# First gathers from two heads, another order of work, more identity products, a gate in four operations, an end in four pieces

**Trace summary.** How to read it: one execution, slowest core, us unless ns; L and a number is a source line. 1 busy time by engine, 2 the same in 40 slices (tenths; PEclk the granted TensorE clock), 3 DMA queues, 4 the chain that set the end, 5 groups by cost and what they waited for, 6 DMA issues and landing times.

```text
span 890.8 us, 15493 instructions
## 1 busy us (share of the span) xinstructions
PE 660.8 (74%) x4914; PEld 572.3 (64%) x4914; DVE 645.9 (73%) x2921; ACT 386.0 (43%) x1471; POOL 519.8 (58%) x548
## 2 busy tenths in 40 slices
PE   2877788799688878787887888789867867453227
PEld 1766677568577767766876777668657747353226
DVE  3898956866888997887887788788875765481323
ACT  0001136265346375545655555655452562151235
POOL 0004420000477777777777777777777777777774
PEclk9999999888797899797978888897988677676658
DMA  9999970000133333333333333333333333333332
GB/s 360 414 416 415 409 252 8 1 1 1 56 106 106 103 107 101 106 106 106 103 104 105 104 106 104 102 107 105 101 107 107 104 104 105 105 105 107 106 105 79
DMA packets 35164, 119.07 MB, mean 134 GB/s; under 512 B 8963, under 2 KB 11403, under 8 KB 34699
## 3 DMA queue, kind: packets, MB, share of 16 engines
q0 software_dynamic: 24576, 67.14, 25.8%
q1 hardware_dynamic: 9788, 46.38, 13.0%
q10 hardware_dynamic: 720, 4.57, 1.4%
HBM read 117.01 MB, written 1.05 MB: 133 GB/s over the span
## 4 chain that ended last, share of the span: by engine, by line
POOL 29%; PE 25%; DVE 16%; issue 11%; DMA 9%; ACT 8%; SPq 0%; PEld 0%; POOLq 0%; PEldq 0%; DVEq 0%; ACTq 0%
POOL ring L374 28%; DMA ring<-weight 8%; PE ps L1691 6%; PE ps L1764 4%; PE ps L1659 4%; PE ps L1753 2%; ACT mask_mem L545 2%; PE ps L1622 2%; ACT eqk L470 2%; PE ps L1578 1%; DVE ring L899 1%; PE ps L1743 1%; DVE mask_mem L1117 1%; PE ps L1725 1%; DMA ring<-table,idx_all 1%
## 5 line engine op out<-in xcount | busy, mean ns | idle before, releaser
L374 POOL DMA_INDIRECT ring<-table,idx_all x512 | 493.8, 964 | 270.2 <-issue 153.2
L1764 PE MATMUL ps<-ring,mask_mem 128*128 128x128 f32 x992 | 142.7, 309 | 59.3 <-ACT mask_mem L545 59.2
L545 ACT ACTIVATE mask_mem<-fc_sb,val 128x128 f32<-128x128 f32 x496 | 151.4, 405 | 71.0 <-DVE val L1138 52.9
L1764 PEld LDWEIGHTS ps<-ring,mask_mem 128*128 128x128 f32 x992 | 139.0, 225 | 64.1 <-ACT mask_mem L545 61.1
L1117 DVE SCALAR_TENSOR_TENSOR mask_mem<-ring,q_now 128x128 f32<-128x128 f32 x496 | 111.7, 287 | 82.3 <-DMA ring<-table,idx_all 81.9
L1578 PE MATMUL ps<-ring,x_mem 128*64 128x128 f32 x1248 | 77.7, 281 | 19.1 <-DVE ring L899 16.0
L470 ACT ACTIVATE eqk<-ps,nmax 128x64 f32<-128x64 f32 x256 | 76.3, 340 | 35.0 <-DVE nmax L949 35.0
L1578 PEld LDWEIGHTS ps<-ring,x_mem 128*64 128x64 f32 x1248 | 69.5, 140 | 27.3 <-DVE ring L899 23.2
L1691 PEld LDWEIGHTS ps<-rhs_v,t8t 128*128 128x128 f32 x512 | 69.8, 213 | 25.9 <-issue 14.2
L899 DVE TENSOR_TENSOR ring<-ring,mask_mem 128x1792 f32<-128x1792 f32 (+1 forms) x42 | 77.7, 1888 | 11.2 <-DMA ring<-weight 11.1
L1691 PE MATMUL ps<-rhs_v,t8t 128*128 128x128 f32 (+1 forms) x512 | 73.4, 296 | 16.4 <-DVE t8t L1018 9.2
(11 more groups left out here) (169 smaller groups left out, 1163.3 us busy)
## 6 DMA issues: line engine op xcount, KB each, us to landing
ring<-weight SPq DMA_DIRECT2D x20, 1664.0 KB, 11.1
ring<-table,idx_all POOLq DMA_INDIRECT x512, 2.8
ring<-weight SPq DMA_DIRECT2D x6, 832.0 KB, 9.8
mats<-packed ACTq DMA_DIRECT2D x1, 2820.0 KB, 13.5
mask_mem<-mask SPq DMA_DIRECT2D x1, 2496.0 KB
x_mem<-x_t SPq DMA_DIRECT2D x1, 1248.0 KB
ring<-weight SPq DMA_DIRECT2D x1, 896.0 KB, 9.1
mats<-packed ACTq DMA_DIRECT2D x1, 845.0 KB, 4.7
```

What stands on the lines that cost most here:

```text
L374: pool.indirect_dma_start(out=rows_got[:, s, :], out_offset=None, in_=table, in_offset=bass.IndirectOffsetOnAxis(ap=idx_all[:, t, s:s + 1] ...
L545: last = nc.scalar.activation(diag[:, m % 2, k, :], ident, ACT.Copy, scale=val[:, s:s + 1])
L1764: last = mm(bank(UP, 0, P), diag[:, m % 2, k, :], rows_got[:, s, P:2 * P], start=(s == 0), stop=(s == SLOTS - 1))
```

**Old kernel.**

| | before |
|---|---|
| median of three executions | 891.78 us |
| profiled execution, its own time | 892.56 us |
| its span in the profile | 890.8 us |
| TensorE busy | 660.8 us (74%) |
| VectorE busy | 645.9 us (73%) |
| ScalarE busy | 386.0 us (43%) |
| GpSimd busy | 519.8 us (58%) |
| of it, 512 gathers (line 374) | 493.8 us, 964 ns each |
| mean granted TensorE clock | 0.847 of full speed |

**Reference program.**

```python
h = tok(x)                                   # einsum('bg,egp->bep', x, weight * mask) + bias
h = h + attn(layernorm(h))                   # fast_ff, ffn, fast_ff
h = h + ffn(layernorm(h))

# ffn: product keys
qh = (q_tok @ Wq.T + bq).reshape(-1, H, 2, HALF)
s, idx = top_k(einsum('nhcf,hcef->nhce', qh, keys), 8)
all_scores = s[:, :, 0, :, None] + s[:, :, 1, None, :]
best_s, best_pos = top_k(all_scores.reshape(-1, H, 64), 8)
x = gelu(einsum('nd,nhkd->nhk', q_tok, w_down[indices]))
out = einsum('nhk,nhkd->nd', x * softmax(best_s), w_up[indices])
```

**Change tried.** Heads are searched in pairs: `key_products` and `key_tops` now take both halves of two heads at a time, where they took one half of four. The first index list, and with it the first gathers, covers two heads and 16 slots, where it covered four heads and 32. The query products come in groups of 2, 4 and 2 heads. The group norms of later tiles, and much else, stand at other places in the lists of VectorE, ScalarE and TensorE, in the prologue and in the step. Identity products stand at many more places of TensorE's prologue. The cubic of the gelu takes two operations in place of three, and the gate's first product no longer needs the tanh. The last sixteen slots are worked off as 8, 4, 2 and 2, where they were 8, 4 and 4.

```diff
+PAIR = H // 4
+QUERY_HEADS = ((0, 2), (2, 6), (6, 8))
...
-        PIECES = ((SLOTS - 2 * SP, SLOTS - SP), (SLOTS - SP, SLOTS - SP // 2), (SLOTS - SP // 2, SLOTS))
+        PIECES = ((SLOTS - 2 * SP, SLOTS - SP), (SLOTS - SP, SLOTS - SP // 2), (SLOTS - SP // 2, SLOTS - 2), (SLOTS - 2, SLOTS))
...
-                    if t == 0 and c == CHUNKS // 2:
+                    if t == 0 and c == PAIR * K // CS:
                         pool.wait_ge(idx_ready, 2)
...
             def key_tops(t, n):
-                q = SEARCHED[n]
-                c, lo = q // 2, 4 * (q % 2)
                 dve.wait_ge(scores_ready, at(t, 4, n + 1))
...
-                for i in range(4):
-                    chosen_line.did(v.max(best[:, c, lo + i, :], src[:, P * i:P * (i + 1)]))
+                for i in range(2 * PAIR):
+                    c, h = i // PAIR, PAIR * n + i % PAIR
+                    chosen_line.did(v.max(best[:, c, h, :], src[:, P * i:P * (i + 1)]))
...
             def cube(t, c):
...
-                line.did(v.tensor_tensor(g1[:, slots], xd[:, slots], xd[:, slots], ALU.mult))
+                line.did(v.scalar_tensor_tensor(g1[:, slots], xd[:, slots], 0.044715, xd[:, slots], ALU.mult, ALU.mult))
                 line.settle()
-                line.did(v.tensor_scalar(g2[:, slots], g1[:, slots], 0.044715, 1.0, ALU.mult, ALU.add))
+                v.scalar_tensor_tensor(g3[:, slots], g1[:, slots], 1.0, xd[:, slots], ALU.add, ALU.mult).then_inc(u_ready, 1)
+
+            def gate(t, c):
+
+                line = gate_line
+                slots = slice(CS * c, CS * (c + 1))
+                line.did(v.tensor_tensor(g4[:, slots], xd[:, slots], w_now[:, slots], ALU.mult))
+                dve.wait_ge(th_ready, at(t, CHUNKS, c + 1))
                 line.settle()
...
+                v.scalar_tensor_tensor(val[:, slots], th[:, slots], 1.0, g4[:, slots], ALU.add, ALU.mult).then_inc(val_ready, 1)
...
                 scale_keys(0, 0)
+                add_rows(2)
                 scale_queries(0, 0)
+                norm_group(2)
                 move_outs(0, 0, 0)
...
-                add_rows(2)
+                add_rows(3)
                 add_right(0, 0, 0)
                 add_right(0, 0, 1)
-                norm_group(2)
                 dve.wait_ge(product[0][1], at(0, PRODUCTS, P_Z))
                 scale_keys(1, 0)
-                scale_queries(1, 0)
                 add_first(0)
                 norm_start(0)
-                add_rows(3)
-                norm_group(3)
-                add_bias(0)
+                scale_queries(1, 0)
                 move_far(1, 0, 0)
                 pick_near(1, 0)
-                move_outs(1, 0, 0)
                 move_far(1, 0, 1)
+                add_bias(0)
+                substitute(1, 0, 0)
                 end_feed(0)
                 norm_second(0, None)
...
                 add_right(1, 0, 1)
...
+                norm_group(3)
...
+                key_tops(0, 0)
+                substitute(2, 0, 0)
                 end_feed(1)
                 norm_second(1, None)
...
+                substitute(2, 0, 1)
+                pair_tops(0, 0, PAIR)
+                spread_inverse(2, 0, 0)
                 move_outs(2, 0, 0)
+                maxima(1, 1, 0)
+                pair_numbers(0, 0, PAIR)
...
+                pair_tops(0, PAIR, H)
+                pair_numbers(0, PAIR, H)
...
+                product_queries(0, 0)
+                keep_busy(5, UP)
+                key_products(0, 0)
```

The step's lists, of which this is a part on VectorE:

```diff
                 if f is not None:
                     maxima(f, 0, 0)
-                if t is not None:
-                    move_outs(t, 1, 1)
                 if c is not None:
-                    dot(c, 1)
+                    hand_over_query(c)
+                if m is not None:
+                    norm_second(m, None)
                 if t is not None:
                     add_right(t, 1, 0)
                 if c is not None:
-                    cube(c, 0)
+                    dot(c, 0)
+                    dot(c, 1)
```

More of the change, by code:

```diff
@@ L524, in product_queries @@
             def product_queries(t, n):
[L525 to L528, removed]
+                act.wait_ge(qh_ready, at(t, len(QUERY_HEADS), n + 1))
+                first, end = QUERY_HEADS[n]
+                for h in range(first, end):
+                    nc.scalar.activation(qh_t[:, h, :], bank(QUERY_BANK[n], P * (h - first), P * (h - first + 1)),
+                                         ACT.Identity, bias=mat("bq", h, 1)).then_inc(qh_moved, 1)
             def top_exp(t):
@@ L558, in last_diagonals @@
                     act.wait_ge(up_done, at(LAST, PARTS, PARTS - 3 + n))
-                for s in range(first, end if n < 2 else end - 2):
+                for s in range(first, end):
                     last = nc.scalar.activation(diag[:, s // SP % 2, s % SP, :], ident, ACT.Copy, scale=val[:, s:s + 1])
@@ L672, in prologue @@
                 gelu(0, 2)
+                move_scaled(2, 1)
+                diagonals(0, 3)
                 move_slabs(2, 1)
+                move_queries(2, 1)
                 diagonals(0, 4)
+                diagonals(0, 5)
                 move_norm(3, 2)
-                move_queries(2, 1)
+                relu(3)
+                move_first(2, 1, 0)
+                gelu(0, 3)
             def step(f, m, t, c, d):
+                before = c if c != LAST else None
                 behind = d if d != LAST else None
[L681 to L684, removed]
+                if c is not None:
+                    top_exp(c)
                 if f is not None:
                     beta(f, 0)
+                    exps(f, 0, 0)
                 if t is not None:
-                    move_first(t, 1, 0)
                     move_first(t, 1, 1)
                 if behind is not None:
[L691 to L694, removed]
+                    diagonals(d, 6)
                 if t is not None:
                     move_last(t, 1, 0)
[L697 to L700, removed]
+                if f is not None:
+                    exps(f, 0, 1)
                 if t is not None:
@@ L704, in step @@
                     move_keys(f, 0)
-                    move_queries(f, 0)
-                    move_scaled(f, 0)
+                if c is not None:
+                    gelu(c, 0)
                 if t is not None:
@@ L709, in step @@
                 if f is not None:
+                    move_scaled(f, 0)
+                if behind is not None:
+                    diagonals(d, 7)
+                if f is not None:
                     move_slabs(f, 0)
+                if c is not None:
+                    gelu(c, 1)
                 if t is not None:
                     move_norm(t, 4)
+                if f is not None:
+                    move_queries(f, 0)
+                if t is not None:
+                    product_queries(t, 0)
                 if m is not None:
                     move_norm(m, 3)
-                if behind is not None:
-                    diagonals(d, 7)
                 if t is not None:
-                    product_queries(t, 0)
                     product_queries(t, 1)
-                if c is not None:
-                    diagonals(c, 0)
+                    product_queries(t, 2)
                 if f is not None:
@@ L745, in step @@
                 if c is not None:
-                    diagonals(c, 3)
+                    gelu(c, 2)
                 if m is not None:
-                    move_scaled(m, 1)
+                    exps(m, 1, 1)
+                    move_slabs(m, 1)
+                    move_queries(m, 1)
+                if f is not None:
+                    move_norm(f, 2)
                 if c is not None:
                     diagonals(c, 4)
-                if m is not None:
-                    move_slabs(m, 1)
-                    move_queries(m, 1)
-                if t is not None:
-                    top_exp(t)
-                if f is not None:
-                    move_norm(f, 2)
+                if f is not None:
+                    relu(f)
+                if c is not None:
+                    diagonals(c, 5)
+                if before is not None:
+                    gelu(c, 3)
+                if m is not None:
+                    move_first(m, 1, 0)
             prologue()
@@ L1385, in prologue @@
-                dot(0, 5)
-                dot(0, 6)
-                dot(0, 7)
+                dot(0, 3)
+                add_right(3, 0, 1)
+                cube(0, 1)
+                dot(0, 4)
+                gate(0, 1)
+                dot(0, 5)
+                scale_keys(2, 1)
+                cube(0, 2)
+                dot(0, 6)
+                residual(2)
+                gate(0, 2)
                 add_first(3)
-                cube(0, 2)
                 scale_queries(2, 1)
-                gate(0, 2)
@@ L1396, in prologue @@
                 move_far(2, 1, 1)
+                substitute(2, 1, 0)
+                move_outs(2, 1, 0)
```

(194 more changed lines are left out.)

570 lines of the change are left out of this document (268 added, 302 removed).

**Predicted.** GpSimd's row of 512 gathers was taken to set the end. VectorE work out of tile 0's way (-8.9 us), TensorE's clock (-2), the end (-1) and a stall (+2) summed to -10 us: 882 us, between 870 and 893.

**Outcome.** The edit saved 0.67% of the run time.

The changed kernel took 888.64 us, the median of eleven executions, against 891.93 us for eleven of the kernel before. The ratio is 0.9933, with an interval of 0.991 to 0.9956; it leaves out the changed kernel's two slowest executions (896.29 and 896.62 us) as a slow state, and by the medians of all eleven the ratio is 0.9963. So the kernel is faster by 0.4 to 0.7%. Its executions spread more than those of before (880.78 to 896.62 us against 890.76 to 894.93). The profiled one took 888.64 us, with a span of 886.8 us.

The account below looks back on a forecast made before the run.

Parts of the forecast that it names:

- The first gather counts in full: GpSimd's row of 512 gathers: whatever lets the first start earlier comes off the end, if the other engines follow.
- The norms' places: VectorE before the first gather: two blocks of other tiles' work leave tile 0's way, 4.1 and 4.8 us, 8.9 together.
- The clock before the first gather: Prologue: identity products may raise TensorE's clock and give another 1 to 3 us, counted as 2 us.
- The search of two heads: Before the first gather: searching two heads, not four, is shorter, but other tiles' work stands behind it; counted as nothing.
- The stall after sixteen gathers: Other six heads' indices are due after 16 gathers, about 20 us, not 32; a stall of 2 us.
- The end: After the gathers: two slots less in the last piece and one gate operation less give 1 us.
- The loop: Steps of 64 gathers, 81 us: the new order can win back 4.2 us or lose as much; counted as zero.
- strongest way to a slower end: Loop: new order makes steps longer than the gathers, 2 us in some seven, 14 us, near 896 us; slower overall 0.15.

**Why the prediction was right in direction and range, and wrong in the loop.**

The prediction was 882 us, 10 us faster: 8.9 us from VectorE work taken out of tile 0's way, 2 us from TensorE's clock before the first gather, 1 us at the end, less 2 us for a stall after sixteen gathers, and nothing either way in the loop. Measured were 888.64 us and a ratio of 0.9933 (0.991 to 0.9956). In the profiled executions the span fell by 4.0 us: 9.0 won before the first gather, 6.5 lost in the loop, 1.5 won at the end. Two misses almost cancelled by luck: the stall of 2 us did not come, and a search that was counted as nothing cost 2.5 us.

**Main cause.** The row of 512 gathers on GpSimd sets the end. The change let it start 9.0 us earlier (222.49 us, not 231.45), and in the profiled execution 8.8 us of that went back into two new waits in the loop, 4.50 and 4.27 us, for the next tile's index list. In both steps TensorE ran the key search at half clock, 0.50 of 2.4 GHz for 22 us in which it was busy 21.8 us. With identity products in the two gaps of TensorE just ahead of that search, the clock was 1.00 there, no wait for indices was left in the loop, and the kernel took 880.47 us (879.11 to 882.07). Two other runs bear it out: without nineteen of the prologue's identity products four lists were late, with the group norms of later tiles put back two, and behind each stood a search at 0.50.

**The first gather counts in full: right.** With the first gather held back until all eight heads were searched, it started 19.5 us later, and the span was 898.6 us, where 886.8 + 19.5 less 8.2 for the two lost waits (8.8 us, less two plain gaps of 0.3) gives 898.1. A second execution of that run took 916.14 us and has no trace.

**The norms' places, 8.9 us: about right.** With the group norms of later tiles put back ahead of tile 0's two norms, tile 0's feed-forward sum came 8.7 us later and the first gather 10.7 us later (233.2 us). TensorE's clock between the two was also lower there (0.75 against 1.00 from 170 to 190 us), so the last 2.0 us may be the clock. The norms are not the whole of the prologue: at the feed-forward sum the changed kernel was 6.2 us ahead of the kernel before, and 5.3 more came by the end of the second layer, with the 2.5 of the search lost behind it; what else gave and took in these stretches was not tested.

**The clock before the first gather, 1 to 3 us: at its low end.** Without nineteen identity products on tile 0's way the first gather started 1.0 us later, with a clock of 0.93 from 190 to 210 us and 0.69 from 210 to 222 us, where it had been 1.00. What the prologue's other identity products are worth was not measured.

**The search of two heads, counted as nothing: it cost 2.5 us.** From the sum behind tile 0's second layer to its first index list it took 19.0 us before (211.96 to 230.97) and 21.5 us after (200.53 to 222.03). By the timeline, the stretch from VectorE's first maxima of key scores to the list holds 8.0 us of other tiles' work (210.10 to 216.30 and 218.28 to 220.09 us), where the kernel before had 0.6 us (222.78 to 223.36); without it the search took 6.0 us (of 14.0 from 208.02), against 9.7 (of 10.3 from 220.70) for four heads. No run takes that work out. So the prologue gave 9.0 us, not the 10.9 forecast.

**The stall after sixteen gathers, 2 us: none.** The list for the other six heads was ready at 241.3 us, and the seventeenth gather started at 243.06 behind a plain gap of 0.30 us.

**The end, 1 us: 1.5 us.** From the last gather's start to the end it took 7.53 us, not 9.05.

**The loop, counted as zero: the step that failed.** GpSimd's waits for TensorE fell by 3.9 us (4.2 to 0.3), of which plain gaps took back 1.6, and 8.8 us were lost to index lists: 6.5 us longer in all. The forecast compared 81 us of gathers with busy times below 70 us and a mean clock, and from means no wait is seen. What decides is a chain through the step: VectorE's dots wait for a gather halfway through a tile (4.95 us in the first late step), then come the query norm, the key products, the searches and the list, and the list has to be there when the tile's 64 gathers are done. In the first three steps the clock came back to full during the search, and the list was ready 2.6 to 4.0 us early (464.73 us for a gather that started at 467.37). At half clock norm to list took 37.4 us, and the list was late. With the dots put behind the query norm the list that had come at 551.9 us came at 542.1, no wait for indices was left, and the kernel took 881.86 us. Either edit is enough to undo the loss. Only the first shows a cause by itself: behind the moved dots the clock, too, came back to 1.00, and the dots' wait gave 4.1 of the 9.8 us.

How little room there was could be read in the trace of the kernel before: in four of its steps the next list was ready 0.7 us ahead of the gather that needed it, as here (475.72 + 0.22 = 475.94, for 476.62).

```profile
475.72 0.22 DVE L1091 SCALAR_TENSOR_TENSOR idx_all<-half_i 128x64 uint32<-128x64 f32 x1
...
476.62 0.95 POOL L374 DMA_INDIRECT ring<-table,idx_all  x1 [0.30 <-issue]
```

The prediction's strongest way to a slower end was just this, a step longer than the gathers; it put 2 us in every one of seven steps, and the trace had 4.4 us in two.

**What stays open.** The kernel's executions lay between 880.8 and 896.6 us. One late list costs 4.0 to 4.2 us beyond the plain gap, so by estimate the span would be 878.6 us without any and about 895 with four, and the eleven spans lie between 879.0 and 894.8. The mean clock goes the same way: 0.890 to 0.897 in the three executions up to 882.55 us, 0.875 to 0.883 in the six from 887.86 to 891.14, 0.863 and 0.865 in the two above 896. So late lists are the likely reason of the spread, but only one execution of this kernel has a trace. What lets the clock recover in one step and not in the next was not settled: ahead of the search of the step in time TensorE idled 4.75 and 2.45 us, ahead of the late one 2.98 and 2.34. The length of that idle time does not decide: in the traces of the changed kernel and of three of the edits, the idle time ahead of the query norm's transposition was 1.4 to 5.3 us where the clock recovered and 1.6 to 5.1 us where it did not.

The clock's rows agree with one thing that the Trainium skill says and not with another. "TensorE: Matmul & The Clock Gate", Part 1, What's actually happening, gives two levels, 1.2 and 2.4 GHz, set by how busy the engine has lately been, and the late searches stood at 0.50 where the same stretch with identity products ahead of it stood at 1.00. By the same section activity releases the throttle; here 21.8 busy us in 22 did not, twice, and the measurement decides. The durations bear the clock out: a group of eight key products took 2.50 us there and 1.48 us in the step before.

**What to carry to other kernels.**

When the bottleneck is made to start earlier, look for the cycle with the least room that runs from it through the other engines and back, and add up that one chain at the lower clock as well as the higher; busy shares and a mean clock hide it. In such a cycle 2.6 to 4.0 us to spare at full clock were too little at half clock, so a wide spread of times can itself be a sign of it. Two cures are worth trying: fill the engine's gaps just ahead of the stretch that needs the clock, and move the wait that begins the chain behind the work that ends it.

**What was not expected of the hardware.**

TensorE stayed at half clock through 22 us in which it was busy 99% of the time (21.77 of 22.00 us), twice in one execution, and six times more in the traces of two edits, while in the step before it had come back to 0.97 in the window from 444 to 448 us. Adding work to it made the kernel faster: 34 identity products in each step took 4.6 and 3.3 us where they were watched, where TensorE had idled for 2.98 and 2.34 us, and the time fell from 888.64 to 880.47 us.
